# Attention in batches of three, three and two key chunks, and a reordered start of a whole-layer kernel

## What was changed

Attention takes batches of 3, 3 and 2 chunks, 12 to a block instead of 16. Six banks hold scores; `av` has one bank, which VectorE copies to SBUF at the end of a block before the next block's values start; the normalisation then works on the copy. The small jobs use the third chunk's second bank during batches of two. `w32` and `wlo` have six buffers instead of four, `qb` one instead of two. At the start the four row tiles are loaded first and the weight follows in column halves; the moments of the next tile are taken while ScalarE works on this one; only half of the weight is split ahead of the first group. The bounds of the first pair are computed between groups 57 and 63, from the first pair's maxima, and those of the other pairs by two jobs inside attention.

```diff
+BATCH = []
+for _n in range(NBK):
+    _it = _n * NRC
+    for _k in range(12):
+        BATCH.append((_it, 2 if _k % 3 == 2 else 3))
+        _it += BATCH[-1][1]
+NBT = len(BATCH)
+OF = [t for t, (_, _m) in enumerate(BATCH) for _i in range(_m)]
...
-         [("ws",), ("mht",), ("mhb",), ("mt", 0), ("mb", 0)])
-JOB_AFTER = {}
+         [("mht", 0), ("mhb", 0), ("mt", 0), ("ws",), ("mb", 0)])
+JOB_AT = {2: ("mht", 1), 5: ("mhb", 1)}
 for _p in range(1, NP):
     _jobs = [("q", _p, k) for k in range(4)] + [("mt", _p), ("mb", _p)]
     for _k, _j in enumerate(_jobs):
-        JOB_AFTER[64 * (_p - 1) + 20 + 4 * _k] = _j
+        JOB_AT[48 * (_p - 1) + 3 * (5 + _k) + 2] = _j
 for _k in range(16):
-    JOB_AFTER[64 * 7 + 6 + 3 * _k] = ("w", _k // 2, _k % 2)
+    JOB_AT[48 * 7 + 3 * _k + 2] = ("w", _k // 2, _k % 2)
...
-        w32 = alloc(p2, "w32", [128, 4, 1024], F32)
-        wlo = alloc(p2, "wlo", [128, 4, 1024], BF16)
-        qb = alloc(p2, "qb", [128, 2, 4096], F8)
+        w32 = alloc(p2, "w32", [128, 6, 1024], F32)
...
+        wlo = alloc(p2, "wlo", [128, 6, 1024], BF16)
+        qb = alloc(p2, "qb", [128, 4096], F8)
         ps = [psum(p2, f"ps{i}") for i in range(4)]
         psm = psum(p2, "psm")
-        av1 = psum(p2, "av1")
-        av0 = psum(p2, "av0")
-        pm = psum(p2, "pm")
-    av = [av0, av1]
+        av = psum(p2, "av")
+        ps += [psum(p2, f"ps{i}") for i in range(4, 6)]
+    pm = ps[5]
...
# SyncE
-        for k in range(8):
-            if k % 2 == 0:
-                load_x(k // 2)
-            sy.dma_start(out=raw[:, k // 4, (k % 4) * E:(k % 4 + 1) * E],
-                         in_=pw_h[k * 128:(k + 1) * 128, :]).then_inc(d_pw[k], 16)
+        for r in range(4):
+            load_x(r)
+        for o in (0, 512):
+            for k in range(8):
+                sy.dma_start(out=raw[:, k // 4, (k % 4) * E + o:(k % 4) * E + o + 512],
+                             in_=pw_h[k * 128:(k + 1) * 128, o:o + 512]).then_inc(d_pw[k + o // 64], 16)
...
# TensorE
+            if t is not None:
+                te.wait_ge(a_e, 2 * BATCH[t][0])
...
-        te.wait_ge(d_c, 48)
+        te.wait_ge(d_id, 16)
...
                     if s == 0 and j == 0:
+                        te.wait_ge(a_pw, c + 1)
+                    if s == 0 and j == 2:
                         te.wait_ge(g_pw, c + 1)
+                    if s == 4 and j == 0 and c == 0:
+                        te.wait_ge(g_pw, 16)
...
-            if 57 <= s < 61:
-                job("q", 0, s - 57)
-        te.wait_ge(v_hl, 64)
-        for j in FIRST[4:]:
-            job(*j)
+            if 55 <= s < 59:
+                job("q", 0, s - 55)
+            elif s == 59:
+                te.wait_ge(d_c, 32)
+                job("mht", 0)
+            elif s == 60:
+                job("mhb", 0)
+            elif s == 61:
+                job("mt", 0)
+                job("ws")
+            elif s == 62:
+                job("mb", 0)
...
-            if it >= 2:
-                te.wait_ge(a_e, 2 * (it - 1))
+            t = OF[it]
+            i = it - BATCH[t][0]
+            if t and i < 2:
+                te.wait_ge(a_e, 2 * (BATCH[t - 1][0] + i) + 2)
+            elif i == 2:
+                last = t - 1 if t == 0 or BATCH[t - 1][1] == 3 else t - 2
+                if t:
+                    te.wait_ge(a_e, 2 * BATCH[last][0] + 6)
+                if t == 0 or jobs_before(t) > jobs_before(last):
+                    te.wait_ge(v_ms, jobs_before(t))
...
-            if t % 16 == 0 and n >= 2:
-                te.wait_ge(v_at, n - 1)
+            if t % 12 == 0 and n:
+                te.wait_ge(v_ae, n)
...
-                value(it, wl[i], 0, last=True)
+                mm = value(it, wl[i], 0, last=True)
+            if t % 12 == 11:
+                mm.then_inc(t_al, 1)
...
         for t in range(NBT):
             if t + 1 < NBT:
-                scores(2 * t + 2)
-                scores(2 * t + 3)
+                for it in range(BATCH[t + 1][0], sum(BATCH[t + 1])):
+                    scores(it)
+                if t + 1 in JOB_AT:
+                    job(*JOB_AT[t + 1], t=t + 1)
             batch(t)
-            if t in JOB_AFTER:
-                job(*JOB_AFTER[t])
...
# ScalarE
         for r in range(4):
-            split_pw(2 * r)
-            split_pw(2 * r + 1)
             std_hi(r)
+            if r >= 2:
+                for u in range(4 * r - 8, 4 * r - 4):
+                    split_pw(u)
...
+            if s < 2:
+                for u in range(4 * s + 8, 4 * s + 12):
+                    split_pw(u)
...
-                if it >= 4:
-                    ac.wait_ge(t_av, it // 2 - 1)
+                if it >= 6:
+                    ac.wait_ge(t_av, OF[it - 6] + 1)
...
# VectorE
+        moments(0)
+        norm(0)
         for r in range(4):
-            norm(r)
+            if r < 3:
+                moments(r + 1)
             norm_lo(r)
+            if r < 3:
+                norm(r + 1)
             if r:
                 tile_lo(r - 1)
...
+        def values_out(n):
+            v.wait_ge(t_al, n + 1)
...
+            v.tensor_copy(at32[:], av[:]).then_inc(v_ae, 1)
...
-            v.tensor_tensor(at32[:], av[n % 2][:], rbc[:],
-                            ALU.mult).then_inc(v_at, 1)
+            v.drain()
+            v.tensor_tensor(at32[:], at32[:], rbc[:], ALU.mult).then_inc(v_at, 1)
...
-            low(2 * t)
-            low(2 * t + 1)
+            if t in JOB_AT:
+                job(*JOB_AT[t])
+            low(BATCH[t][0])
+            low(BATCH[t][0] + 1)
+            if n and bt == 0:
+                values_out(n - 1)
+            if BATCH[t][1] == 3:
+                low(BATCH[t][0] + 2)
```

More of the change, by code:

```diff
@@ L39, with jobs_before @@
     for _k, _j in enumerate(_jobs):
-        JOB_AFTER[64 * (_p - 1) + 20 + 4 * _k] = _j
+        JOB_AT[48 * (_p - 1) + 3 * (5 + _k) + 2] = _j
 for _k in range(16):
-    JOB_AFTER[64 * 7 + 6 + 3 * _k] = ("w", _k // 2, _k % 2)
-JOB_NO = {j: i for i, j in enumerate(FIRST + [JOB_AFTER[t] for t in sorted(JOB_AFTER)])}
+    JOB_AT[48 * 7 + 3 * _k + 2] = ("w", _k // 2, _k % 2)
+JOB_NO = {j: i for i, j in enumerate(FIRST + [JOB_AT[t] for t in sorted(JOB_AT)])}
+def jobs_before(t):
+    return len(FIRST) + sum(1 for u in JOB_AT if u < t)
 def stored_before(s):
@@ L194, in build_program @@
     f_wd = alloc(ff, "f_wd", [128, 32, E], F8)
+    f_gT = alloc(ff, "f_gT", [128, INNER], BF16)
     pf_g = [psum(ff, f"pf_g{i}") for i in range(2)]
@@ L208, in x_row @@
         return (xr if i % 4 < 2 else xr2)[:, i % 2, :]
-    d_c = sem("d_c"); v_c = sem("v_c"); d_bd = sem("d_bd"); g_bd0 = sem("g_bd0")
+    d_id = sem("d_id"); d_c = sem("d_c"); v_c = sem("v_c"); d_bd = sem("d_bd"); g_bd0 = sem("g_bd0")
     g_bd = sem("g_bd")
     d_xa = [sem(f"d_xa{i}") for i in range(4)]
-    d_pw = [sem(f"d_pw{i}") for i in range(8)]
+    d_pw = [sem(f"d_pw{i}") for i in range(16)]
     a_pw = sem("a_pw"); g_pw = sem("g_pw")
@@ L241, in build_program @@
     job_bank = {("q", 0, k): ps[k] for k in range(4)}
[L242 to L246, removed]
+    job_bank.update({("mht", 0): ps[0], ("mhb", 0): ps[1], ("mt", 0): ps[2], ("ws",): ps[0],
+                     ("mb", 0): ps[3]})
     def h_part(s, l):
@@ L289, in _ @@
                 if c < 2:
-                    sy.wait_ge(a_pw, 8)
-                    sy.wait_ge(g_pw, 8)
+                    sy.wait_ge(a_pw, 16)
+                    sy.wait_ge(g_pw, 16)
                 else:
@@ L345, in _ @@
                 sy.wait_ge(t_s, 2 * 128 * 7)
-                sy.wait_ge(t_av, 64 * 7)
+                sy.wait_ge(t_av, 48 * 7)
                 for ib in range(4):
@@ L377, in _ @@
                 load_hb(p + 1)
-                sy.wait_ge(t_av, 64 * p)
+                sy.wait_ge(t_av, 48 * p)
                 turn_h(p + 1)
@@ L413, in _ @@
         gp.drain().then_inc(g_bd0, 1)
[L414 to L418, removed]
+        for u in range(16):
+            k, o = u % 8, (u // 8) * 512
+            gp.wait_ge(a_pw, u + 1)
+            gp.tensor_tensor(pw_lo[:, k, o:o + 512],
+                             raw[:, k // 4, (k % 4) * E + o:(k % 4) * E + o + 512],
+                             pw_hi[:, k, o:o + 512], ALU.subtract).then_inc(g_pw, 1)
         gp.wait_ge(d_bd, 64)
@@ L434, in store_ternary @@
         def store_ternary(c):
-            m, k = c // 8, c % 2
+            m = c // 8
             gp.wait_ge(a_tq, c + 1)
@@ L438, in store_ternary @@
                 dst = (wgq_h, wuq_h)[m][:, :, c % 8, :]
-                gp.dma_start(out=dst, in_=qb[:, k, :].rearrange("q (b n) -> q b n", n=512)
-                             ).then_inc(o_wq[k], 16)
+                gp.dma_start(out=dst, in_=qb[:].rearrange("q (b n) -> q b n", n=512)
+                             ).then_inc(o_wq, 16)
             else:
@@ L443, in store_ternary @@
                 gp.dma_start(out=wdq_h[:, t0:t0 + 4, :],
-                             in_=qb[:, k, :].rearrange("q (b n) -> q b n", n=E)
```

(170 more changed lines are left out.)

27 lines of the change are left out of this document (12 added, 15 removed).

## The computation

```python
h = jnp.einsum('bse,end->bsnd', x, proj_weight)          # x is already normalised
q = jnp.einsum('bsnd,ndh->bsnh', h, attn_weight)
scores = jnp.einsum('bsnh,brnh->bsnr', q, h) / head_dim
w = jax.nn.softmax(scores, axis=-1)
v = jnp.einsum('brnd,ndh->brnh', h, value_weight)
attn_out = jnp.einsum('bsnr,brnh->bsnh', w, v)
x = x + attn_out.reshape(b, s, -1) @ out_w.T + out_b
x = x + ffn(layernorm(x))                                # ternary weights, 8-bit activations
```

## The kernel as it stood

| What | Before |
|---|---|
| Time, median of 3 runs (range) | 3029.18 us (3025.9 to 3030.17) |
| Profiled execution, its own time | 3028.97 us |
| Span of its slowest core (core 0) | 3026.8 us |
| PE busy, share of the span | 2952.9 us, 98% |
| DVE, ACT, POOL busy | 2034.8, 1784.0, 280.4 us |
| Exponential of 128x512, count, mean | 2048, 694 ns |
| Four exponentials back to back (two chunks) | 2.42 us |
| One quantising piece on ACT (128x1024, every fourth chunk) | 1.16 us |
| Low half of 128x1024 on DVE, count, mean | 1024, 1276 ns |
| Score matmul, mean | 379 ns |
| PE idle ahead of the low-half `av` matmuls | 12.6 us, of it 10.7 us for DVE |

### One profiled run, no edit

The page is one execution under the profiler, slowest core; times in us unless marked ns, Lnnn a source line. Parts: engine busy times, 40 slices in busy tenths (PEclk is TensorE's granted clock), DMA queues, the critical chain, the costliest instruction groups (busy, mean ns, idle before and its releaser), DMA issues.

```text
span 3026.8 us, 76058 instructions; the slowest of 8 cores (3013.2 to 3026.8 us)
## 1 busy us (share of the span) xinstructions
PE 2952.9 (98%) x28589; PEld 1236.3 (41%) x28589; DVE 2034.8 (67%) x2421; ACT 1784.0 (59%) x2682; POOL 280.4 (9%) x249
## 2 busy tenths in 40 slices
PE   4999999999999999999999999999999999999999
PEld 2444433333333333333333333333344444444444
DVE  4656557778778778778778788788754454545453
ACT  3466658888888888888888876766521111111120
POOL 3100000000000000000000033000100000000000
PEclk8999999999999999999999999999999999999999
DMA  4477851142241342142142140031041222222212
GB/s 141 168 263 268 261 133 44 51 109 77 73 105 51 79 106 62 61 106 75 47 108 77 51 96 13 9 102 41 9 143 40 65 49 66 49 67 49 67 36 49
DMA packets 226083, 262.30 MB, mean 87 GB/s; under 512 B 185280, under 2 KB 185408, under 8 KB 220352
## 3 DMA queue, kind: packets, MB, share of 16 engines
q1 hardware_dynamic: 213568, 215.49, 26.5%
q0 software_dynamic: 12160, 41.95, 4.1%
HBM read 177.31 MB, written 42.07 MB: 72 GB/s over the span
## 4 chain that ended last, share of the span: by engine, by line
PE 92%; DVE 4%; issue 1%; ACT 1%; DMA 1%; SPq 0%; DVEq 0%; ACTq 0%; POOL 0%; POOLq 0%
PE ps L589 22%; PE av L602 22%; PE ph L567 11%; PE pf_g L673 7%; PE pf_u L681 7%; PE pf_d L695 7%; PE psm L626 7%; PE pf_d L655 5%; DVE wlo L926 4%; ACT w L759 1%; PE pm L530 1%; DMA msks<-msk 1%; PE pth L505 0%; PE ptl L508 0%; PE pm L535 0%
## 5 line engine op out<-in xcount | busy, mean ns | idle before, releaser
L926 DVE TENSOR_TENSOR wlo<-w 128x1024 bf16<-128x1024 f32 x1024 | 1267.8, 1276 | 367.1 <-ACT w L759 364.1
L759 ACT ACTIVATE w<-ps,cb 128x512 f32<-128x512 f32 x2048 | 1242.7, 694 | 324.1 <-PE ps L589 314.4
L589 PE MATMUL ps<-qq,hb 64*128 64x512 bf16 x6144 | 755.4, 379 | 2.9 <-ACT w L759 1.5
L602 PE MATMUL av<-w,vv 128*32 128x512 bf16 x8192 | 562.9, 392 | 2.2 <-issue 2.1
L794 ACT ACTIVATE f_sg<-pf_g,f_sc 128x512 f32<-128x512 f32 x128 | 87.9, 687 | 628.4 <-PE pf_g L673 628.2
L589 PEld LDWEIGHTS ps<-qq,hb 64*128 64x128 bf16 x6144 | 257.9, 94 | 472.5 <-issue 241.0
L602 PE MATMUL av<-wlo,vv 128*32 128x512 bf16 x4096 | 322.8, 378 | 12.6 <-DVE wlo L926 10.7
L626 PE MATMUL psm<-w,onesb 128*32 128x512 bf16 x2048 | 329.6, 394 | 0.3 <-DVE sums L931 0.2
L602 PEld LDWEIGHTS av<-w,vv 128*32 128x32 bf16 x8192 | 172.1, 94 | 344.6 <-issue 221.4
L626 PE MATMUL psm<-wlo,onesb 128*32 128x512 bf16 x2048 | 308.0, 379 | 0.0
L673 PE MATMUL pf_g<-f_wg,f_xT 128*128 128x512 fp8e4 x1024 | 243.2, 380 | 3.1 <-DMA f_xT<-f_xq 3.1
(11 more groups left out here) (125 smaller groups left out, 2184.1 us busy)
## 6 DMA issues: line engine op xcount, KB each, us to landing
raw<-wgT SPq DMA_DIRECT2D x16, 2048.0 KB, 10.4
raw<-wuT SPq DMA_DIRECT2D x16, 2048.0 KB, 9.6
raw<-wdT SPq DMA_DIRECT2D x16, 2048.0 KB, 10.9
xa<-x_full SPq DMA_DIRECT2D x32, 512.0 KB, 10.2
h_d<-hst POOLq DMA_DIRECT2D x48, 256.0 KB, 7.1
hb<-h_d SPq DMA_DIRECT2D x6, 2048.0 KB, 11.4
rbc<-rc_d SPq DMA_DIRECT2D x64, 128.0 KB, 4.8
at_d<-ahl POOLq DMA_DIRECT2D x32, 256.0 KB, 2.8
```

The source lines that it names most:

```text
L589: mm = te.matmul(ps[2 * (it % 2) + hx][:], h[64 * hx:64 * hx + 64, hl, rc * 128:(rc + 1) * 128], q[64 * hx:64 * hx + 64, ql, sc * 512:(sc ...
L602: te.matmul(av[n % 2][32 * g:32 * g + 32, :], v[:, vl, rc, 32 * g:32 * g + 32], w[g // 2], start=(first and rc == 0), stop=(last and rc == ...
L759: ac.activation(w32[:, it % 4, 512 * hx:512 * (hx + 1)], ps[2 * (it % 2) + hx][:], AFT.Exp, bias=cb[:, p % 2, 2 * sc + hx:2 * sc + hx + 1] ...
L926: v.tensor_tensor(wlo[:, k, :], w32[:, k, :], w16[:, k, 1::2], ALU.subtract).then_inc(v_wl, 1)
```

## On the chip

Change in run time: -1.5%.

The changed kernel takes 0.9848 of the time before (95% interval 0.9824 to 0.9871): 2980.49 and 2983.84 us against a median of 3028.56 us, about 46 us less. Two of its four executions ran with a lower granted clock on one die (0.85 and 0.96, against 0.998) and are left out of the ratio.

A forecast was written before the change was run, and what follows sets the result against it. TensorE was taken to set the time wherever the change acts. Savings of 30 - 4 + 13 + 8 = 47 us (attention, waits, start, bounds) gave about 2982 us, range 2958 to 2998.

The forecast's parts named there:

- Attention: In attention, 128 batches fewer save 25 to 40 us, 30 likely, less 4 us taken off for waits.
- the price of a batch: In attention on TensorE, about 0.25 us per batch is paid for changing matmul shape and not for passes.
- The 4 us taken off for waits: In attention, 4 us deducted from the gain for waits at the single value bank's copy.
- The single value bank: At block ends, a copy of about 0.7 us, mostly hidden behind some 2.5 us of other TensorE work.
- The start: Before the projection, transposes no longer wait for the mask; four tiles at about 6 us of VectorE each: 13 us earlier.
- The bounds: Between last projection matmuls and first scores, computing bounds between projection groups removes these 8 us.
- The way to a slower time: In attention, TensorE waits one 0.69 us exponential per eight chunks, 128 times: 88 us, kernel about 3070 us; slower 0.04.

## Afterwards

### Why the prediction was right in sum and wrong in one term

The kernel was forecast at 2982 us and takes about 2982 us (0.9848 of 3028.56). The sum of 47 us was right by luck: an error of about 9 us in one term was made up by the others. Mean spans of the eight cores fell by 48.4 us: attention 30.6 (forecast 26: 30 for fewer batches less 4 for waits), the start 16.4 (forecast 13), the feed-forward stage 2.1 (not forecast and not explained; it differs by 2 to 5 us between runs that leave it alone), the bounds between the projection groups -0.7 (forecast 8).

**Attention: the main cause, right in mechanism, with the price of a batch a little too high and waits that were not paid.** The main cause of the measured outcome is the batch of three: 128 batches fewer, at 0.20 us each, are 26 of the 48 us. With the change kept and every batch cut back to two chunks, attention took 1819.2 instead of 1733.3 us and the kernel 3069.47 us, 1.0135 of the time before. The forecast priced the changes of matmul shape at about 0.25 us a batch and took 30 us for 128 batches as likely. Undisturbed, eight chunks take 13.28 us in batches of two, in the kernel before and in each of three runs that put batches of two back, and 13.08 us in batches of 3, 3 and 2: 0.20 us for the one batch removed. The 0.25 took every pass at 0.22 us; the values' matmuls that read the exponentials' high halves at a stride come about 0.23 us apart for a pass where the others come 0.21 apart, and that is paid by the pass and does not go away with batches. A batch has two changes of the tile shape, from scores to values and from sums back to scores, and loses 0.10 us in the scores' stretch up to the first and 0.09 us in the sums' stretch up to the second; in the values' stretch, whose next matmuls have the same shape, it loses 0.01. The Trainium skill says of such changes (TensorEngine Tiling (Array Packing), Key Properties) that changing the tiling mode drains TensorE; the trace agrees with a cost per change, about 0.10 us for each of the two.

The remaining 5 us of the net 30.6 are spread: the batches of the normalisation came out 3 us cheaper, plain batches 2. The 4 us taken off for waits were not paid: TensorE waited 11.6 us in attention for VectorE's low halves, and 11.2 before (means of eight cores). What the runs also show is that the rest of the change, without the larger batches, costs attention time: 55 us more than before with one value bank (1819.2 against 1763.9), 28 us with two (1792.4), 19 us with two and the jobs back in their old place (1783.1). Larger batches cover these waits. So the gain is not from six buffers or from moved jobs by themselves.

**The single value bank: nearly free, as forecast, and only because batches are three.** The forecast gave TensorE some 2.5 us of other work while VectorE copies the bank, and took off 4 us for all waits. Measured, this other work is 2.4 us, and the copy ends 0.6 us before the bank is needed: 0.7 us of the 2.4 are the copy, and 1.1 go by before it, while VectorE takes two low halves that stand ahead of it, which the forecast left out. With batches of two the copy began 2.1 us after the bank was complete, TensorE waited about 1.2 us at a block start, and a second value bank gave 27 us back. Whether the copy placed ahead of the low halves would do as much was not run.

**The start: right mechanism, 16.4 for 13 us.** The forecast had the projection start 13 us earlier, without the wait for the mask and with a row tile for each 6 us of VectorE. Dropping the wait for the mask alone, in the kernel before, brought the first projection matmul 4.9 us forward; the other 11.5 us are the earlier tiles with overlapped moments and the later split of the weight, which were not run apart. Tiles then came every 4.2 to 5.4 us, not every 6. One reason is in the rows: VectorE's subtract-and-scale of a tile took 1.2 to 2.5 us beside GpSimd's split of the weight, in the kernel before and in that kernel without the wait for the mask, and takes 0.81 us for the first three tiles of the changed kernel, where that split starts at 21.5 instead of 10.1 us (0.90 for the fourth, beside it). The Trainium skill has the two engines share their SBUF interfaces (GPSIMD Engine Reference, Specifications); the trace agrees, though no run moved GpSimd's work alone.

**The bounds: the step that failed.** The forecast had the jobs that compute the bounds of the first pair moved in between the last projection groups, and "the bounds between groups remove these 8 us"; the 7.9 us between the last projection matmul and the first scores did go, and the projection became 8.6 us longer. The first job of the bounds waited until VectorE had taken out all four query groups, the last of which VectorE reaches only after the group in between is projected: TensorE stood for 4.4 us, and the eight matmuls after it took 3.50 us for 1.89, at a lower granted clock. So the stretch from the first projection matmul to the first scores took 369.6 us, and 369.0 before. With that wait shortened to the one bank that the job writes, it fell to 363.1 us. About 2 of the 8 us remain, which were not taken apart; the jobs' own matmuls, now between groups, are among them. The forecast moved work into a stream that it took to be full, without checking what the moved work waits for there.

**The way to a slower time** (one exponential of waiting in each eight chunks, 88 us) did not come about: waits for ScalarE came to about 2 us, and those for VectorE's low halves stayed as they were. With batches of two, TensorE's waits in attention came to 60 us, 36 of them at the block starts, where a second value bank removed them with ScalarE's work unchanged. So the danger was real, but on the side of the smaller batches and of the one bank, not of the exponentials.

### What to carry to other kernels

A larger batch can give twice: fewer changes of matmul shape, and a longer stretch of TensorE work behind which a copy on another engine disappears. Price both, and price what the banks taken for it cost if the stretch were shorter. For such a copy, count from the end of what its engine has queued ahead of it, not from the end of what it reads. When small dependent jobs are moved between groups of a busy engine, follow each job's wait to the instruction that ends it, and to the place of that instruction in its own engine's queue; a wait for "all jobs before" is easily longer than the gap that was to be filled.

### What the runs showed of the hardware

A change between the tile shapes of the scores (64 rows) and of the values and sums (32 columns) cost TensorE about 0.10 us each way, and going from values to sums, with the same shape, 0.01 us.

The stop of TensorE ahead of the first job of the bounds cost more than its length. After 4.4 us without a matmul, half of the ordinary clock was granted for a while, 1.2 GHz against 2.4: over the 10 us from 376 us the granted clock was 0.83 on five cores of the changed kernel and 0.66 on three. On core 3 (0.83) the next two runs of eight matmuls took 3.50 and 2.01 us instead of 1.89 each; with the stop removed, the granted clock is 1.00 there on all eight cores and the rows are 1.89 us. Of the 6.5 us won by removing it, 4.4 are the stop and some 2.0 the slower matmuls (mean of eight cores; 1.7 on core 3). The Trainium skill names these two levels and ties the lower one to how busy TensorE has been (TensorE: Matmul & The Clock Gate, Part 1); the rows agree.
